# u, n and w transposed into two 64-row halves, with counts taken on VectorE

## The chip, the cores and the metric

The kernel runs on one core of one Trainium2 chip. The metric is the device time of one execution in microseconds (us). TensorE is PE in the profile, VectorE is DVE, ScalarE is ACT, GpSimd is POOL, SyncE (which issues most DMAs) is SP.

## What is computed

For each of 8 images the reference embeds 784 patches (layer norm, two products, silu), adds 77 text tokens, and runs one attention block and one feed-forward block on them. Because the 784 patch tokens occur three times in the sequence, the kernel computes each once and weights it by three. Per image it works on 861 tokens of 64 values, kept as 7 tiles of 123 tokens. Cut to what the change touches:

```
u = layernorm(h);  n = layernorm(u) * gamma + beta         # 861 x 64
q, k, v = n @ W_qkv.T;  gate = sigmoid(u @ W_gate.T + b_gate)
attention of 8 heads of 32, out * gate @ W_final, residual -> h2
w = layernorm(h2)
weights = w @ wr + br                                       # one number per token
hidden = gelu(w @ w1 + b1);  y = hidden @ w2 + b2
the 1190 tokens with the largest weights (of 2429) get y * weight added; all get + w + h2
```

Whether a token is among the largest is found by counting, for each of the 861 tokens, how many have a larger weight; a patch token counts three times.

## The kernel before, in words

Every engine has its own program, ordered by hand; semaphores tie them together. A prologue prepares image 0; then come 8 iterations (`first`, six times `steady`, `last`) of 14 steps; an epilogue finishes the last image. Step s treats one of two head quads and one of 7 key tiles. At each step there are four `scores` (one for each head): PE writes 123 x 861 scores into a PSUM slot (L1490, L1492), DVE takes the maximum (L1044), ACT writes the exponentials and their sum (L843) and so frees the slot. Behind the four scores PE runs `attend` of the step before (L1504). There are three PSUM slots, used in turn; PE's next job waits until the slot's former user has drained it.

All other products are jobs hung between these scores at fixed places (step, head): `NEXT_JOBS` for the next image, `OWN_JOBS` for this one, `FFN_JOBS` for the image before. Each takes a slot in the same turn. The ones that matter here:

- A8 and A9 transpose u and n (7 transposes each, L1375, at (8,0) and (8,2)), C1 transposes w (at (3,2)). They leave 64 rows, plus one row of ones for biases and zeros up to 96 rows. ACT copies each out of PSUM in two pieces (`evict`, L704).
- `project` (L1381) makes q0, k0 (at (9,0), (9,2)), q1, k1 (at (0,2), (1,0)), g0, g1 (at (6,2), (7,0)), C2 (the weights, at (4,0)), C3, C4 (hidden, at (4,2), (5,2)): the 861 columns go through as 512 and 349, one after the other. An f32 product is two instructions in the trace.
- `values` (L1477) makes v1 and v0 (at (7,2), (11,0)), 7 products each.
- C7 (`count_heavier`, L1539, at (8,2)) sums 7 comparison tiles into one row of counts, ACT copies the row out, C8 (L1548, at (10,0)) transposes it back to tokens, and `candidates` on DVE (at (10,1)) takes it from there. POOL's `find_edge`, DVE's `tied_tokens` (12,3), PE's C6 (13,0) and DVE's `selection` (13,0) follow.
- The comparison tiles are made by `compare` on DVE (L1100): two at (5,2) and one each at (6,0), (6,2), (7,0), (7,2), (8,0).
- n is found from u by DVE (statistics at (7,2), centring at (7,3)) and POOL (`finish_norm`).
- POOL's order in an iteration: norm of x, half of the table gathers, norm of w, base, text sum, norm of y, patch scales, `gelu_arg` 0 and 1 (three elementwise operations each on 128 x 861), norm of u, norm of n, `find_edge`, hub, the other gathers, three `finish`.

Of the kernel before, what the change touches and what calls it, by code (L numbers as in the profile page):

```python
# [56 lines left out]
FIRST = BANK - KA  # L57
SPARE = D - DH
# [5 lines left out]
NEXT_JOBS = {(2, 0): ["A4"], (3, 1): ["A5"], (4, 3): ["A6"], (6, 0): ["A7"], (8, 0): ["A8"], (8, 2): ["A9"],  # L64
# [3 lines left out]
            (8, 2): ["C7"], (9, 2): ["C5"], (10, 0): ["C8"], (13, 0): ["C6"]}  # L68


def body_jobs(nxt, prev):
# [3 lines left out]
    for s in range(STEPS):  # L75
        for h in range(HQ):
# [7 lines left out]
    "prologue": ["W5", "W6", "P1", "P2", "W7", "P3", "A4", "A5", "W1", "W2", "W3", "W4", "A6", "A7",  # L84
                 "A8", "A9", "q0", "k0", "v0", "A1", "A2", "A3"],
# [3 lines left out]
    "epilogue": ["F", "C1", "C2", "C3", "C4", "C2b", "C7", "C8", "C5", "C6"],  # L89
# [30 lines left out]
def build(nc, x, x_txt, p, out):  # L120

    ctx = ExitStack()
    with ctx:
# [16 lines left out]
        copies = sb("copies", [128, 1], BF16)  # L140
# [6 lines left out]
        col = sb("col", [128, 12])  # L147
# [29 lines left out]
        st = {k: sb(f"st_{k}", [128, T, 6]) for k in ("p", "x", "y", "u", "n", "w")}  # L177
        mv = {k: sb(f"mv_{k}", [128, T, 2]) for k in ("p", "x", "y", "u", "n", "w")}
# [12 lines left out]
        uT = sb("uT", [KP, NU])  # L191
        nT = sb("nT", [KP, NU])
# [12 lines left out]
        raw_qkv = e_flat[:, 0:6 * D].rearrange("p (k n) -> p k n", k=6)  # L205
        raw_gate = e_flat[:, 6 * D:8 * D].rearrange("p (k n) -> p k n", k=2)
        raw_final = e_flat[0:D, 8 * D:8 * D + INNER]
        qkv_t = e_flat[0:D, 1024:1024 + 3 * INNER]
# [13 lines left out]
        wT = sb("wT", [KP, NU])  # L222
# [5 lines left out]
        less = [sb(f"less{t}", [P, NU], BF16)[:, :] for t in range(T)]  # L228
# [56 lines left out]
        less_ready = sem("less_ready")  # L285
# [92 lines left out]
        NTW_SP, NTW_ACT, NW = 14, 5, 15  # L378
# [5 lines left out]
        def _(sp):  # L384
# [35 lines left out]
            for n, name in enumerate(("L0_attn_ln_gamma", "L0_attn_ln_beta"), 4):  # L420
                load_w(col[0:D, n:n + 1], column(p[name]), True)
# [73 lines left out]
        def _(pool):  # L495
# [9 lines left out]
            for count in (base_ready, cand_ready, out_ready, stored, take_ready):  # L505
# [8 lines left out]
            step(pool.memset(copies[:, :], 3.0))  # L514
            step(pool.memset(neg_half[:, :], -0.5))
# [7 lines left out]
            step(pool.affine_select(out=copies[:, :], in_=copies[:, :], compare_op=ALU.is_gt, fill=1.0,  # L523
                                     base=PI, pattern=[[0, 1]], channel_multiplier=-1))
# [118 lines left out]
            def prologue():  # L643
# [8 lines left out]
                finish_norm("n", 0, n2, P, n_ready)  # L652
# [4 lines left out]
            def iteration(body, b, nxt, prev):  # L657
# [18 lines left out]
                if nxt:  # L676
                    finish_norm("u", b + 1, u, P, u_ready)
                    finish_norm("n", b + 1, n2, P, n_ready)
# [21 lines left out]
        def _(act):  # L700
# [11 lines left out]
            def fill_rows():  # L712

                act.wait_ge(fill_ready, 1)
                for tile, n in ((x2T, NI), (uT, NU), (nT, NU), (wT, NU)):
                    chain(copy(tile[D:KP, :], zeros7[D:KP, 0:1].to_broadcast([KP - D, n])))
                chain(copy(pnT[FC:FC + 1, 1, :], ones[FC:FC + 1, 0:1].to_broadcast([1, NI])))
                chain.sync()
                for tile, n in ((x2T, NI), (uT, NU), (nT, NU), (wT, NU)):
                    chain(copy(tile[D:D + 1, :], ones[D:D + 1, 0:1].to_broadcast([1, n])))  # L720
# [23 lines left out]
            def qkv_gate_weights():  # L744
# [6 lines left out]
                chain(copy(wroute[0:D + 1, :], col[0:D + 1, 7:8].to_broadcast([D + 1, P])))  # L751
                j = Job("prologue", "W1", 0)
                j.wait_filled(act)
                chain(copy(qkv_t[:, :], j.tile[0:D, 0:3 * INNER]))
                chain.sync()

                chain(act.activation(col[0:D, 6:7], col[0:D, 4:5], ACT.Copy, scale=float(DH) ** -0.5))
                chain.sync()
                chain(act.activation(wqkv[0:D, 0:INNER], qkv_t[:, 0:INNER], ACT.Copy, scale=col[0:D, 6:7]))
                j.drain(act.activation(wqkv[0:D, INNER:3 * INNER], qkv_t[:, INNER:3 * INNER], ACT.Copy,  # L760
                                       scale=col[0:D, 4:5]))
                j = Job("prologue", "W2", 0)
                j.wait_filled(act)
                j.drain(copy(wgate[0:D, :], j.tile[0:D, 0:INNER]))
# [926 lines left out]
```

## Time and profile before

| | |
|---|---|
| Runs | 1117.95, 1118.22, 1123.91 us (median 1118.22) |
| Profiled execution | 1124.43 us; its span 1121.9 us |
| Prologue to the first score | 108.7 us |
| First iteration to last iteration | from 108.7 to about 1060 us |
| Epilogue | from about 1061 us to the end |

"Busy" is time in which an engine had an instruction running. The chain of waits follows the last instruction back to what released it; only time that stands on it set the end. PEclk and "clock" are the granted share of TensorE's full clock.

### The profile page before, as it was taken

The page shows a single profiled execution, that of the slowest core. Times are in us where ns is not written, and L with a number is a line of the kernel's source. Part 1 is how long each engine was busy: PE and PEld are TensorE (multiplying, and loading weights), DVE is VectorE, ACT ScalarE, POOL GpSimd, SP SyncE. Part 2 cuts the span into 40 slices and gives each one's busy share as a digit, 9 for nine tenths or more (in the row PEclk, how much of TensorE's full clock was granted, in tenths as well). Part 3 has the DMA queues.
Part 4 walks back from the last instruction along what each step waited for, and adds up shares of the span by engine and source line. Part 5 has one row for each costly group of instructions (what it writes and reads, how often), then busy time and mean ns, then how long its engine had stood idle before and what let it go on. Part 6 is the DMA issues. An engine that isn't in the chain of part 4 may idle for free.

```text
span 1121.9 us, 17671 instructions
## 1 busy us (share of the span) xinstructions
PE 963.5 (86%) x5720; PEld 454.4 (40%) x5720; DVE 756.8 (67%) x1735; ACT 667.7 (60%) x1244; POOL 495.3 (44%) x522
## 2 busy tenths in 40 slices
PE   1527999999999999999999999999999999989754
PEld 1415343443444444444444344443443344434232
DVE  6230786679657885789567866788577966767624
ACT  5113677666666677577656667567766665656510
POOL 6844624165147621855068513764076605130230
PEclk9997999999989999999989999999999998999955
DMA  2103202110212002300222012300212021200000
GB/s 49 24 7 72 59 1 55 38 40 1 46 31 76 1 7 58 80 6 0 49 46 56 0 29 44 78 1 0 58 43 51 0 47 37 61 1 2 18 5 22
DMA packets 52794, 36.41 MB, mean 32 GB/s; under 512 B 39980, under 2 KB 48665, under 8 KB 52761
## 3 DMA queue, kind: packets, MB, share of 16 engines
q1 hardware_dynamic: 46100, 32.58, 12.1%
q0 software_dynamic: 4896, 3.05, 1.8%
q10 hardware_dynamic: 1764, 0.37, 0.2%
q8 instruction: 17, 0.28, 0.1%
q14 instruction: 17, 0.13, 0.0%
HBM read 9.65 MB, written 4.97 MB: 13 GB/s over the span
## 4 chain that ended last, share of the span: by engine, by line
PE 56%; DVE 21%; issue 11%; POOL 6%; ACT 4%; POOLq 1%; DVEq 0%; DMA 0%; ACTq 0%
PE slot L1490 21%; DVE negmax L1044 11%; PE o_acc L1504 10%; PE slot L1388 9%; PE slot L1381 7%; ACT e_flat L843 3%; POOL rows_flat L556 2%; PE slot L1375 2%; DVE less L1100 2%; PE slot L1477 2%; PE slot L1539 2%; DVE st_p L980 1%; DVE x2T L1015 1%; ACT pn_flat L788 1%; PE slot L1530 1%
## 5 line engine op out<-in xcount | busy, mean ns | idle before, releaser
L1044 DVE TENSOR_REDUCE negmax<-slot 123x1 f32<-123x861 f32 x448 | 464.5, 1049 | 238.4 <-PE slot L1492 234.6
L843 ACT ACTIVATE e_flat<-slot,negmax 123x861 f32<-123x861 f32 x448 | 436.7, 976 | 304.1 <-DVE negmax L1044 301.1
L1490 PE MATMUL slot<-k,q 64*123 64x430 f32 x896 | 422.3, 571 | 31.7 <-ACT e_flat L843 29.7
L1492 PE MATMUL slot<-k,q 64*123 64x431 f32 x896 | 423.0, 572 | 0.0
L1490 PEld LDWEIGHTS slot<-k,q 64*123 64x123 f32 x896 | 137.1, 184 | 226.8 <-issue 104.5
L1504 PE MATMUL o_acc<-e_flat,vs 123*32 123x349 f32 (+1 forms) x1792 | 188.6, 538 | 3.5 <-DVE vs L1061 2.5
L556 POOL DMA_INDIRECT rows_flat<-in_L_txt_tables,ids_now x153 | 152.0, 993 | 52.0 <-issue 48.0
L1492 PEld LDWEIGHTS slot<-k,q 64*123 64x123 f32 x896 | 137.2, 184 | 0.0
L626 POOL PARTITION_ALL_REDUCE edge<-edge x8 | 3.0, 377 | 232.6 <-issue 232.6
L1504 PEld LDWEIGHTS o_acc<-e_flat,vs 123*32 123x32 f32 x1792 | 47.7, 110 | 142.1 <-issue 133.6
L843 ACT ACTIVATION_READ_ACCUMULATOR e_flat<-slot,negmax 123x1 f32 x448 | 86.6, 193 | 0.0
L1381 PE MATMUL slot<-nT,wqkv 96*128 96x349 f32 (+1 forms) x128 | 57.0, 572 | 6.0 <-ACT e_flat L843 4.9
L1061 DVE TENSOR_TENSOR vs<-v,rden 123x128 f32<-123x128 f32 x112 | 43.9, 392 | 3.8
L1100 DVE TENSOR_SCALAR less<-route,w_tok 123x861 bf16<-123x861 f32 x56 | 45.9, 837 | 0.2 <-DVEq L1094 0.2
L1388 PE MATMUL slot<-wp,x2T 96*112 96x64 f32 x224 | 27.8, 281 | 17.5 <-DVE x2T L1015 13.3
L1388 PE MATMUL slot<-w,pnT 96*112 96x64 f32 x252 | 37.1, 325 | 5.9 <-ACT e_flat L843 4.9
L1388 PEld LDWEIGHTS slot<-w,pnT 96*112 96x112 f32 x252 | 35.6, 235 | 11.1 <-ACT e_flat L843 9.1
L1381 PEld LDWEIGHTS slot<-nT,wqkv 96*128 96x128 f32 x128 | 22.9, 198 | 39.4 <-issue 26.5
L1388 PEld LDWEIGHTS slot<-wp,x2T 96*112 96x112 f32 x224 | 25.7, 194 | 27.3 <-DVE x2T L1015 13.7
L1375 PE MATMUL slot<-ident,x 112*64 112x112 f32 (+1 forms) x168 | 23.1, 282 | 13.2 <-POOL x L595 13.2
L1381 PE MATMUL slot<-wT,wh 96*128 96x512 f32 (+1 forms) x64 | 28.6, 575 | 6.1 <-ACT e_flat L843 6.1
L788 ACT ACTIVATE pn_flat<-patches,neg_mean_rstd,rstd_p 112x192 f32<-112x192 f32 x63 | 30.7, 538 | 2.3 <-POOL neg_mean_rstd L588 2.3
(215 smaller groups left out, 1222.8 us busy)
## 6 DMA issues: line engine op xcount, KB each, us to landing
q<-qn SPq DMA_DIRECT2D x128, 107.6 KB, 2.2
patches<-in_x SPq DMA_DIRECT2D x114, 49.0 KB
k<-kn SPq DMA_DIRECT2D x64, 53.9 KB, 2.0
k<-kn SPq DMA_DIRECT2D x64, 53.8 KB, 2.0
out<-o_c SPq DMA_DIRECT2D x16, 196.0 KB
rows_flat<-in_L_txt_tables,ids_now POOLq DMA_INDIRECT x153
out<-o_c SPq DMA_DIRECT2D x8, 215.2 KB
patches<-in_x ACTq DMA_DIRECT2D x6, 49.0 KB
```

The costliest lines, as they stand in the source:

```text
L556: pool.indirect_dma_start(out=rows[:, n, :], out_offset=None, in_=p["L0_txt_tables"].rearrange("n r d -> (n r) d"), in_offset=bass.Indirec ...
L788: ins = act.activation(pn[:, t, :].rearrange("p (f x) -> p f x", x=PS), patch_tile(t), ACT.Identity, scale=rstd["p"][0:PI, t:t + 1], bias= ...
L843: j.drain(act.activation(e[:, s % 2, h, :, :], j.tile[0:P, FIRST:FIRST + NU].rearrange("p (t q) -> p t q", t=T), ACT.Exp, bias=negmax[:, s ...
L1044: dve.tensor_reduce(out=negmax[:, s % 2, h:h + 1], in_=j.tile[0:P, FIRST:FIRST + NU], axis=AX.X, op=ALU.max, negate=True).then_inc(negmax_ ...
L1061: dve.tensor_tensor(vs[:, r, :, :], v[g][:, t, :].rearrange("p (h d) -> p h d", h=HQ), rden[:, r, :].unsqueeze(2).to_broadcast([P, HQ, DH] ...
L1100: dve.tensor_scalar(less[t], route[:, :], w_tok[:, t:t + 1], None, ALU.is_lt).then_inc(less_ready, 1)
L1375: ins = pe.transpose(j.tile[0:cols, a:a + parts], src(t), ident[0:parts, 0:parts])
L1381: ins = pe.matmul(j.tile[0:rows_, a:z], weights, xT[:, a:z], start=True, stop=True)
L1388: ins = pe.matmul(j.tile[0:parts, t * D:t * D + D], xT[:, t * parts:(t + 1) * parts], weights, start=(i == 0), stop=(i == len(pairs) - 1))
L1490: pe.matmul(j.tile[0:P, FIRST:BANK], q2[g][0:HALF, h, cols], k2[g][0:HALF, h, 0:KA], start=True, stop=True)
L1492: j.fill(pe.matmul(j.tile[0:P, BANK:BANK + KB], q2[g][HALF:128, h, cols], k2[g][HALF:128, h, :], start=True, stop=True))
L1504: ins = pe.matmul(o_acc[DH * h:DH * h + DH, a:z], vs[:, r, h, :], e[:, r, h, :, :].rearrange("p t q -> p (t q)")[:, a:z], start=(t == 0), ...
```

## The change

u, n and w are transposed two token tiles at a time (123 x 128 to 128 x 123): partitions 0 to 63 hold one tile, 64 to 127 the next one. Four transposes make 492 columns of both halves; the pairs start at tiles 0, 3, 5 and 1 (`PAIRS`), so that tile 1 stands in both halves. The weights stand twice, in partitions 0 to 63 and 64 to 127. A `project` is then two products of 430 and 431 columns, one on each half of the rows, as `scores` already are; `values` is four products on the lower half and three on the upper. Biases, gamma and beta move into ACT's evictions; u and n share one PSUM job. n is found from u's variance alone, on POOL. The counts are made by DVE itself, with an accumulating comparison; C7, C8 and ACT's copy of the counts fall away, and `candidates`, `tied_tokens`, C6 and `selection` come earlier.

```diff
-NEXT_JOBS = {..., (8, 0): ["A8"], (8, 2): ["A9"],
+NEXT_JOBS = {..., (8, 2): ["A8"],
-            (8, 2): ["C7"], (9, 2): ["C5"], (10, 0): ["C8"], (13, 0): ["C6"]}
+            (9, 2): ["C5"], (11, 3): ["C6"]}
...
-            load_w(raw_qkv[:, :, :], p["L0_attn_W_qkv"].rearrange("(k r) n -> r k n", r=128))
-            load_w(raw_gate[:, :, :], p["L0_attn_W_gate"].rearrange("(k r) n -> r k n", r=128))
+            for n in range(2):
+                load_w(raw_qkv[:, :, n, :], p["L0_attn_W_qkv"].rearrange("(k r) n -> r k n", r=128))
+                load_w(raw_gate[:, :, n, :], p["L0_attn_W_gate"].rearrange("(k r) n -> r k n", r=128))
...
+            step(pool.memset(copies[:, :].rearrange("p (t q) -> p t q", t=T)[:, :, PI:P], 1.0))
-            for tile in (wp1, wp2, wqkv, wgate, wroute, wh):
+            for tile in (wp1, wp2):
                 step(pool.memset(tile[D:KP, :], 0.0))
...
+            def norm_again(b):
+                chain(pool.tensor_tensor(ve["n"][0:P, :], mv["u"][0:P, :, 1], rstd["u"][0:P, :], ALU.mult))
+                chain.sync()
+                chain(pool.tensor_tensor(ve["n"][0:P, :], ve["n"][0:P, :], rstd["u"][0:P, :], ALU.mult))
+                chain.sync()
+                chain(pool.tensor_scalar(ve["n"][0:P, :], ve["n"][0:P, :], EPS, None, ALU.add))
+                chain.sync()
+                chain(pool.tensor_tensor(rstd["n"][0:P, :], ve["n"][0:P, :], neg_half[0:P, :], ALU.pow))
+                chain.sync()
+                pool.wait_ge(u_ready, b + 1)
+                pool.tensor_tensor(n2[:, :, :], u[:, :, :],
+                                   rstd["n"][0:P, :].unsqueeze(2).to_broadcast([P, T, D]), ALU.mult).then_inc(n_ready, 1)
...
                 if nxt:
                     make_hub(b + 1)
+                    if prev:
+                        Job(body, "C5", b).wait_drained(pool)
                     gather(b + 2, range(0, NS // 2))
...
+            def evict_hub(body, b):
+                j = Job(body, "A8", b)
+                j.wait_filled(act)
+                chain(act.activation(nT[:, :], j.tile[:, BANK:BANK + HU], ACT.Identity, scale=col[:, 4:5], bias=col[:, 5:6]))
+                j.drain(copy(uT[:, :], j.tile[:, 0:HU]))
...
-                    dve.tensor_scalar(less[t], route[:, :], w_tok[:, t:t + 1], None, ALU.is_lt).then_inc(less_ready, 1)
+                    chain.sync()
+                    chain(dve.scalar_tensor_tensor(out=heavier[:, :], in0=route[:, :], scalar=w_tok[:, t:t + 1],
+                                                   in1=copies[0:P, :], op0=ALU.is_gt, op1=ALU.mult,
+                                                   accum_out=heavier_cnt[:, t:t + 1]))
...
-                            if at == (7, 2):
-                                n_stats(b + 1)
-                            if at == (7, 3):
-                                n_center(b + 1)
...
-                            if at == (10, 1):
-                                candidates(body, b, b - 1)
-                            if at == (12, 3):
+                            if at == (8, 1):
+                                candidates()
+                            if at == (11, 2):
                                 tied_tokens(b - 1)
-                            if at == (13, 0):
+                            if at == (11, 3):
                                 selection(body, b, b - 1)
...
+            def half_transposes(j, first, src):
+                for k in range(HT):
+                    a = PAIRS[k]
+                    ins = pe.transpose(j.tile[:, first + k * P:first + (k + 1) * P],
+                                       src[:, a:a + 2, :].rearrange("p t d -> p (t d)"), ident[0:P, 0:P])
+                return ins
+
             def project(j, rows_, weights, xT):
-                for a, z in pieces(NU):
-                    ins = pe.matmul(j.tile[0:rows_, a:z], weights, xT[:, a:z], start=True, stop=True)
-                j.fill(ins)
+                pe.matmul(j.tile[0:rows_, FIRST:BANK], weights[0:HALF, :], xT[0:HALF, 0:KA], start=True, stop=True)
+                j.fill(pe.matmul(j.tile[0:rows_, BANK:BANK + KB], weights[HALF:128, :], xT[HALF:128, CUT:HU],
+                                 start=True, stop=True))
...
+            def hub_transposes(body, c, b):
                 pe.wait_ge(u_ready, b + 1)
                 pe.wait_ge(n_ready, b + 1)
-                transposes(job(body, "A9", c), lambda t: n2[:, t, :], P, D)
+                j = job(body, "A8", c)
+                settle(pe)
+                half_transposes(j, 0, u)
+                j.fill(half_transposes(j, BANK, n2))
...
-                for t in range(T):
-                    ins = pe.matmul(j.tile[0:P, t * 128:(t + 1) * 128], nT[:, t * P:(t + 1) * P], wqkv[:, a:a + 128],
-                                    start=True, stop=True)
+                for k in range(HT):
+                    ins = pe.matmul(j.tile[0:P, k * 128:(k + 1) * 128], nT[0:HALF, k * P:(k + 1) * P],
+                                    wqkv[0:HALF, a:a + 128], start=True, stop=True)
+                    if k:
+                        ins = pe.matmul(j.tile[0:P, BANK + (k - 1) * 128:BANK + k * 128], nT[HALF:128, k * P:(k + 1) * P],
+                                        wqkv[HALF:128, a:a + 128], start=True, stop=True)
                 j.fill(ins)
```

## Rows read from the trace of the kernel before

**Rows 1.** The page: busy time of each engine, and the chain's shares by engine.
```profile
PE 963.5 (86%) x5720; PEld 454.4 (40%) x5720; DVE 756.8 (67%) x1735; ACT 667.7 (60%) x1244; POOL 495.3 (44%) x522
PE 56%; DVE 21%; issue 11%; POOL 6%; ACT 4%; POOLq 1%; DVEq 0%; DMA 0%; ACTq 0%
```
**Rows 2.** Windows of one steady iteration: length, busy of PE, PEld, DVE, ACT, POOL, clock.
```profile
382.00:505.00 123.00, 115.72 (x711) 52.85 (x713) 93.12 (x211) 82.86 (x156) 62.33 (x63) 1.00 0.15 35
```
**Rows 3.** Chain of waits, 360 to 490 us, jobs and scores on PE: start, us, what.
```profile
364.89 0.86 PE slot L1375 x7
...
408.53 2.64 PE slot L1539 x14
...
415.46 1.64 PE slot L1381 x4
417.10 0.55 PE slot L1490
417.66 0.35 PE slot L1490
418.02 0.35 PE slot L1490
418.38 0.35 PE slot L1490
...
426.82 0.84 PE slot L1548 x7
...
433.72 1.72 PE slot L1477 x14
```
**Rows 4.** Chain of waits, the same window, steps 5 and 6, on DVE.
```profile
383.37 1.64 DVE x2T L1015
...
385.28 1.90 DVE less L1100 x2
```
**Rows 5.** Groups by line and shape: busy, mean ns of one, idle before.
```profile
L1044 DVE TENSOR_REDUCE negmax<-slot 123x1 f32<-123x861 f32 x448 | 464.5, 1049 | 238.4 <-PE slot L1492 234.6 <-DVE w_tok L1092 0.8
L843 ACT ACTIVATE e_flat<-slot,negmax 123x861 f32<-123x861 f32 x448 | 436.7, 976 | 304.1 <-DVE negmax L1044 301.1 <-issue 2.4
...
L843 ACT ACTIVATION_READ_ACCUMULATOR e_flat<-slot,negmax 123x1 f32 x448 | 86.6, 193 | 0.0
...
L1150 DVE SCALAR_TENSOR_TENSOR rows_flat<-rows_flat,hz 128x861 f32<-128x861 f32 x8 | 8.4, 1048 | 0.0
```
**Rows 6.** Single lines (L1015, L1100, L618): durations in ns, smallest/median/largest.
```profile
L1015 DVE SCALAR_TENSOR_TENSOR x2T<-x2T,zT x8: 955/1983/1985, 69.6 to 873.8; 64x784 f32<-64x784 f32 x8
L1100 DVE TENSOR_SCALAR less<-route,w_tok x56: 650/661/2392, 261.4 to 1094.4; 123x861 bf16<-123x861 f32 x56
L618 POOL TENSOR_SCALAR pn_flat<-pn_flat x8: 924/2102/2109, 260.7 to 1088.5; 128x861 f32<-128x861 f32 x8
```
**Rows 7.** Timeline of POOL, 400 to 412 us: start, us, what.
```profile
407.09 0.93 POOL L595 TENSOR_TENSOR x<-x,rstd_n 123x448 f32<-123x448 f32 x1
```
**Rows 8.** Chain of waits, the prologue.
```profile
12.94 0.74 POOL wqkv L528
...
78.24 0.94 POOL u L595
...
83.31 0.94 POOL x L595
84.39 1.62 PE slot L1375 x7
...
87.08 5.90 PE slot L1381 x8
```
**Rows 9.** Chain of waits, the epilogue.
```profile
1079.70 7.68 PE slot L1381 x12
...
1088.58 6.53 DVE less L1100 x7
...
1095.15 4.90 PE slot L1539 x14
```

More of the change, by code:

```diff
@@ L57 @@
 FIRST = BANK - KA
+HT = 4
+HU = HT * P
+CUT = KA - (T - HT) * P
+PAIRS = (0, 3, 5, 1)
+ORDER = [*PAIRS, *[a + 1 for a in PAIRS[1:]]]
+PLACE = [ORDER.index(t) for t in range(T)]
 SPARE = D - DH
 LOG3 = float(np.log(3.0)) / SPARE
-NEXT_JOBS = {(2, 0): ["A4"], (3, 1): ["A5"], (4, 3): ["A6"], (6, 0): ["A7"], (8, 0): ["A8"], (8, 2): ["A9"],
+NEXT_JOBS = {(2, 0): ["A4"], (3, 1): ["A5"], (4, 3): ["A6"], (6, 0): ["A7"], (8, 2): ["A8"],
              (9, 0): ["q0"], (9, 2): ["k0"], (11, 0): ["v0"], (11, 2): ["A1"], (12, 0): ["A2"], (13, 1): ["A3"]}
@@ L225, in build @@
         w_tok = sb("w_tok", [P, T])
-        less = [sb(f"less{t}", [P, NU], BF16)[:, :] for t in range(T)]
+        heavier = sb("heavier", [P, NU], BF16)
+        heavier_cnt = sb("heavier_cnt", [P, T])
         above_cnt = sb("above_cnt", [P, T])
@@ L714, in fill_rows @@
                 act.wait_ge(fill_ready, 1)
[L715 to L716 removed]
+                chain(copy(x2T[D:KP, :], zeros7[D:KP, 0:1].to_broadcast([KP - D, NI])))
                 chain(copy(pnT[FC:FC + 1, 1, :], ones[FC:FC + 1, 0:1].to_broadcast([1, NI])))
                 chain.sync()
[L719 to L720 removed]
+                chain(copy(x2T[D:D + 1, :], ones[D:D + 1, 0:1].to_broadcast([1, NI])))
                 chain.sync()
@@ L850, in gelu_z @@
                 wait(act, gelu_ready, 2 * b)
-                j.drain(copy(hz[g][:, :], j.tile[:, 0:NU]))
+                j.drain(act.activation(hz[g][:, :], j.tile[:, FIRST:FIRST + NU], ACT.Identity, bias=col[:, 12 + g:13 + g]))
             def gelu_tanh(b, g):
@@ L1353, in epilogue @@
                 gelu_product(b, 1)
-                candidates(body, b, b)
+                candidates()
                 ffn_output(body, b, b)
@@ L1510, in output_projection @@
                 pe.wait_ge(o_drained, 2 * (b + 1))
-                token_major(job(body, "F", c), P, [(og[g][:, :], wfinal[:, g, :]) for g in range(2)])
+                token_major(job(body, "F", c), P, [(og[g][:, :], wfinal[:, g, :]) for g in range(2)], PLACE)
             def w_transposes(body, c, b):
                 pe.wait_ge(w_ready, b + 1)
-                transposes(job(body, "C1", c), lambda t: w[:, t, :], P, D)
+                j = job(body, "C1", c)
+                settle(pe)
+                j.fill(half_transposes(j, 0, w))
             def routing(body, c):
@@ L1529, in route_transposes @@
                 for t in range(T):
-                    ins = pe.transpose(j.tile[0:P, t:t + 1], route[0:1, t * P:(t + 1) * P], ident[0:1, 0:1])
-                j.fill(ins)
-            def count_heavier(body, c, b):
-                pe.wait_ge(less_ready, T * (b + 1))
-                j = job(body, "C7", c)
-                for a, z in pieces(NU):
-                    for t in range(T):
-                        ins = pe.matmul(j.tile[0:1, a:z], copies[0:P, :], less[t][:, a:z], start=(t == 0), stop=(t == T - 1))
-                j.fill(ins)
-            def count_transposes(body, c):
-                Job(body, "C7", c).wait_drained(pe)
-                j = job(body, "C8", c)
-                settle(pe)
-                for t in range(T):
-                    ins = pe.transpose(j.tile[0:P, t:t + 1], route[0:1, t * P:(t + 1) * P], ident[0:1, 0:1])
+                    a = PLACE[t] * P
+                    ins = pe.transpose(j.tile[0:P, t:t + 1], route[0:1, a:a + P], ident[0:1, 0:1])
                 j.fill(ins)
@@ L1552, in ffn_out @@
                 pe.wait_ge(gelu_ready, 2 * (b + 1))
-                token_major(job(body, "C5", c), P, [(hT[g][:, :], wy[:, g, :]) for g in range(2)])
+                token_major(job(body, "C5", c), P, [(hT[g][:, :], wy[:, g, :]) for g in range(2)], PLACE)
             def count_ties(body, c, b):
```

168 lines of the change are left out of this document (65 added, 103 removed).

## The prediction

> **What bounds the kernel now.** I read the page first: PE is busy 86% of the span, DVE 67%, ACT 60%, and PE holds 56% of the chain that ended last against 21% for DVE [rows 1]. The windows by iteration say that this is no average over unlike parts: a steady iteration of 123 us has 115.7 us of PE at full clock, 93 of DVE and 83 of ACT [rows 2]. Then the chain of waits over one whole turn of the loop, 360 to 490 us. It has two kinds of stretches. From step 7 to step 11, and again in steps 0 to 4, it stays on PE from job to job [rows 3]. In steps 5 and 6 it runs over DVE, which is busy without a gap there: the silu product, two comparisons, the maxima [rows 4]. Where neither is full, the three slots bind: a score (0.90 on the chain [rows 3]), its maximum (1.05) and its exponential (0.98, with the sum's read 1.07 [rows 5]) take, with the handovers, some 3.2 us until the slot is free, 1.06 us for each use of a slot.
>
> So time that leaves PE counts in the first kind of stretch, and time added to DVE counts in the second. The change does both.
>
> **The change part by part: PE.** *Projections.* Nine in a steady iteration; five stand on the chain (q0, k0, q1, k1, C2; 1.50 to 1.71 us, one shown at 1.64), while C3, C4, g0, g1 lie in the DVE stretch and I count them at nothing: DVE's maxima and comparisons hide them, and with that cover gone each would give what the others give. Afterwards a projection has the form of a score: two products of 430 and 431 columns on the two halves of the rows. A score behind another one takes 0.35 + 0.35 us on the chain, one behind another kind of job 0.55 + 0.35; its second half never shows, so it runs beside the first [rows 3]. A projection follows a score, hence 0.7, at worst 0.97. It saves 0.67 to 0.94, and the score behind it up to 0.2 more. I take 0.9, by the nearest row (score behind score): 5 x 0.9 = 4.5.
>
> *Values.* 14 instructions in 1.72 us are 0.123 us each [rows 3]; 4 pairs of two passes make 8 x 0.123 = 0.98. Two jobs save 2 x 0.74 = 1.5 (0 if the weights of the two halves load one behind the other, 1.9 at best).
>
> *Transposes.* Seven take 0.86 us [rows 3], so four take 0.49 and eight 0.98. C1 saves 0.37; A9 (0.85, on the chain) becomes the eight of u and n, +0.13; A8 lay beside DVE. Together 0.2.
>
> *Counts.* C7 (2.64) and C8 (0.84), both on the chain [rows 3]: 3.5. ACT's copy of the counts goes too, and A8, A9 and C1 are copied by three instructions instead of six; ACT holds 4% of the chain [rows 1], so this counts at nothing.
>
> The sum is 4.5 + 1.5 + 0.2 + 3.5 = 9.7 us of PE in a steady iteration. Not all arrives: with shorter jobs the slots come nearer. In the stretch from C7 to C8, 408.5 to 427.7, the work shrinks from 19 to some 14 us, while its 12 slot uses need 12 x 1.06 = 12.7. I take 70%, 6.8 us (ends: half and all).
>
> **DVE.** A comparison becomes an operation with two inputs and an accumulated sum. Before, its median is 0.66 us, and 0.95 where two follow each other beside POOL [rows 4, 6]. DVE's operation with two f32 inputs over 861 columns takes 1.05 [rows 5]. No row shows DVE writing out an accumulator; below it is free, above it is ACT's 0.19 [rows 5]; I take 0.1. That is 1.15 against some 0.85, +0.3. Two inputs bring a second cost: the silu product takes 0.96 alone and 1.98 beside POOL's `gelu_arg`, POOL's own 0.92 becomes 2.10 [rows 6]. One of the two waits for the other. The Trainium skill has the same rule (SBUF — State Buffer, "Who interferes with whom": a VectorE instruction with two inputs in SBUF contends with a GpSimd instruction that reads SBUF, and whoever comes first keeps the port for the whole instruction). The trace agrees, as the 0.96 and 1.98 show. The five comparisons of (5,2) to (7,0) fall among POOL's six `gelu_arg` operations and the norm of u. Each can wait 0 to 1 us; I take two such waits. So 5 x 0.3 + 2 = 3.5 us more in the stretch that DVE binds (1.5 to 6.5). The comparisons at (7,2) and (8,0) lie in PE's stretch, where DVE also loses n's statistics and centring: nothing.
>
> **Moved steps.** `candidates` at (8,1) puts three small operations between maxima; POOL finds the edge some steps sooner, so `tied_tokens` and C6 at (11,2) and (11,3) find it ready. POOL's new wait for C5 has `gather`, 9 indirect DMAs, and the three `finish` behind it; C5 is drained at (9,2), where POOL before had to wait for the counts of (10,1) anyway. Nothing.
>
> **One steady iteration:** -6.8 + 3.5 = -3.3; six of them -20. The first one has no feed-forward jobs: four projections and two values, 5.0 x 0.7 = -3.5. The last has q1, k1, C2, v1, C1, C7, C8, 7.3 x 0.7 - 3.5 = -1.6.
>
> **Prologue.** POOL's fills for the spare weight rows (0.74 for the largest [rows 8]) go and a wider `copies` comes: -1.1. From u to n it is 84.25 - 79.18 = 5.1 us [rows 8]; without DVE's moments some 3.7: -1.4. Eight transposes and two full evictions against seven and two half ones: +0.4. q0 and k0 (5.90 [rows 8]) and v0, 7.5 us together, shrink to about 4, whereupon ACT's three copies are late next: -3. SP's six further loads and the doubled weight transposes lie beside the text gathers, for which PE waits far longer: nothing. Sum -5.
>
> **Epilogue.** Four transposes for seven and one copy: -1. Three projections of 7.68 [rows 9] halve, with starts, to 4.3: -3.4. The comparisons go from 6.53 to some 9.5: +3. C7 (4.90), the copy and C8 (0.9 each) go, -6.9, but before the candidates DVE now has its five gelu operations, 4.8 us, which ran beside C7. Sum -3.5.
>
> **Total:** -20 - 3.5 - 1.6 - 5 - 3.5 = -34 us. The profiled execution took 1124.4 (span 1121.9), so 1090; the median of the runs lies 6.2 lower, so 1084.
>
> **The rivals.** *All of PE's time arrives, and POOL lies out of the comparisons' way:* -9.7 + 1.5 = -8.2 for a steady iteration, -49; with -6, -5 and -8.5 for the rest -68: 1050. For it: the stretches on PE are long and ACT and DVE idle there. Against: the slot turn of 3.2 us.
>
> *The accumulating comparison runs at half rate.* Then it takes 2.0 us instead of 1.15: +0.85 x 5 in seven iterations, +30, and +6 in the epilogue: 1120, no gain. For it: before, no DVE operation accumulates; against: the same form without a sum runs at full rate [rows 5]. The Trainium skill (Vector Engine (DVE) Microarchitecture Reference, section 7, "Points that are easy to get wrong") says that this shape with two SBUF sources that aren't bf16 halves throughput, since no port is left for the accumulator. No row here shows one with an accumulator.
>
> *n comes too late (slower).* PE's job at (8,2) now waits for u and n both; scores, `attend`, q0 are queued behind it, and DVE and ACT behind those. n was ready at 408.0 [rows 7], C7 ended at 411.2. Afterwards n could be ready 1.4 earlier, and PE comes at some 411 (earlier by v1's 0.7, later by DVE's 3.5). POOL can thus lose 4.4 us to comparisons that hold the port; from there on PE stops. Seven comparisons of 2 us would cost POOL up to 14, some 6.5 us of stop on average beside DVE's own +4.3: +7.5 a steady iteration, 1155. Against it: at 1.15 us POOL loses some 4 at most.
>
> *The halves run one behind the other:* projections and values save nothing; -34 + 37: 1121. The scores speak against it [rows 3].
>
> **How the numbers follow.** Forecast 0.65 (its own range 1064 to 1104), all arrives 0.17, half rate 0.10, n late 0.05, no concurrency 0.03. The range 1048 to 1114 reaches over the second case and a part of the third; it takes in the ends of 50 and 100% and of 1.5 to 6.5 us. A measurement of this kernel can't tell less than about 0.5% (5.6 us) from no change. Faster by more than that: 0.65 + 0.17 and a third of the half-rate and no-concurrency cases, 0.85; slower 0.09; within it 0.06.
>
> **What would show it.** The projections at 0.7 to 0.97 us on the chain, L1490's 0.35 behind them; comparisons of 1.15 us, stretched to about 2 where POOL reads; steps 5 and 6 longer, steps 7 to 11 shorter by some 5 us; the first score near 104 us. Comparisons of 1.9 us alone, or PE idle ahead of the transposes of u with POOL's n as releaser, would show it wrong.

## The result and the profile after

The changed kernel takes 1092.71 us (median of 4 runs, 1091.97 to 1093.91); the kernel before, on the same chip, 1121.07 (1117.95 to 1124.3). The ratio is 0.9765, with the interval [0.9734, 0.9797]. The forecast was 1084, its own range 1064 to 1104. So the sum held to 8.7 us. Its terms held much less well, as the steps show.

The page after, busy time and the chain's shares, answers to [rows 1]:

```profile
PE 853.9 (78%) x5476; PEld 399.7 (37%) x5476; DVE 768.5 (70%) x1671; ACT 646.7 (59%) x1203; POOL 515.8 (47%) x534
...
PE 41%; DVE 28%; issue 16%; ACT 9%; POOL 3%; POOLq 1%; DVEq 0%; DMA 0%; ACTq 0%
```

PE lost 110 us of busy time, the span 30.5. The window of one steady iteration (same columns as [rows 2]):

```profile
373.06:494.50 121.44, 104.10 (x681) 47.20 (x683) 92.70 (x200) 80.13 (x149) 62.65 (x61) 0.96 0.15 35
```

PE's work shrank by 11.6 us here and the iteration by 1.6. The clock, 1.00 in the iteration of [rows 2], is 0.96.

To see where the rest went I cut each iteration at the starts of `attend`, which stands once in each step, behind its scores; a step ends where its own `attend` starts. The table below is worked out from the timelines of PE and the windows between these starts. "Step" is the length of a step, a mean over the six steady iterations, in us. "Half" is the time in it at PE's lower level (1.2 GHz, clock 0.50), which is 2 x (1 - clock) x length.

```
        before         after          e1             e10            e12
step    step   half    step   half    step   half    step   half    step   half
0       7.62   0.47    8.69   1.28    7.70   0.05    7.47   0.00    7.33   0.00
1       9.87   0.00   10.31   1.00    9.89   0.00   10.05   0.00   10.22   0.00
2       6.57   0.00    6.57   0.00    6.57   0.00    6.56   0.00    6.57   0.00
3       8.13   0.00    7.68   0.00    7.84   0.00    8.43   0.69    8.43   0.81
4      10.49   0.00   10.54   0.07   10.47   0.10   10.61   0.44   10.58   0.51
5       7.78   0.00    7.41   1.04    7.26   0.47    7.02   0.00    7.17   0.42
6       8.89   0.00   13.15   6.27   10.06   2.84    8.19   0.00    8.19   0.00
7       8.98   0.00    8.48   0.00    8.55   0.00    8.25   0.00    8.40   0.00
8      10.17   0.00    8.54   0.00    9.39   0.00    8.32   0.00    8.31   0.00
9      11.37   0.00   10.75   0.00   10.55   0.00   16.16   8.64   10.75   0.00
10      6.90   0.00    5.76   0.00    6.89   0.00    6.87   0.97    5.75   0.00
11      8.40   0.00    9.29   0.00    8.05   0.00    8.73   0.00    9.40   0.00
12      6.60   0.00    6.52   0.00    6.59   0.00    8.01   0.00    7.83   0.00
13     11.28   4.05    7.77   0.00   10.57   2.39    7.77   0.00    7.77   0.00
sum   123.04   4.52  121.44   9.66  120.38   5.85  122.45  10.75  116.72   1.74
```

Steps 7 to 10 gave back 3.9 us and step 13 another 3.5. Step 6 took 4.3, and steps 0 to 4 took 1.1 in spite of three shorter projections. The six iterations come to -9.6 us, the prologue (to the first `attend`; -6.1 to the first score, 108.7 to 102.6) to -7.0, the first iteration to -2.7, the last (to its last `attend`) to -5.1, the epilogue to -6.2. The columns e1, e10 and e12 belong to experiments below; steps of the other experiments, where named, are means of the same kind.

Step 6 is the place to read closely. Windows of step 6, then of single microseconds in it (columns as in [rows 2]):

```profile
373.06:385.59 12.53, 9.66 (x52) 4.58 (x50) 11.77 (x26) 6.67 (x13) 9.83 (x5) 0.73 0.00 1
...
377.00:378.00 1.00, 0.16 (x2) 0.02 (x1) 1.00 (x3) 0.00 (x0) 1.00 (x1) 1.00 0.00 0
378.00:379.00 1.00, 0.00 (x0) 0.00 (x0) 1.00 (x2) 0.10 (x1) 1.00 (x1) 0.61 0.00 0
379.00:380.00 1.00, 0.00 (x0) 0.00 (x0) 1.00 (x2) 1.00 (x3) 0.91 (x2) 0.50 0.00 0
380.00:381.00 1.00, 0.97 (x4) 0.51 (x6) 1.00 (x1) 1.00 (x3) 0.92 (x2) 0.50 0.00 0
...
384.00:385.00 1.00, 1.00 (x4) 0.62 (x4) 1.00 (x7) 0.64 (x2) 0.00 (x0) 0.50 0.03 8
385.00:386.00 1.00, 1.00 (x8) 0.16 (x8) 0.86 (x10) 1.00 (x3) 0.00 (x0) 0.97 0.00 0
```

PE stands still for 2.9 us, from 377.2 to 380.0 (2.9 to 3.8 us in the six iterations). While it does, its clock falls to 0.50, and stays there until 385. What ends the gap is in PE's timeline (idle before it and its releaser in brackets):

```profile
380.03 1.07 PE L1500 MATMUL slot<-k,q 64*123 64x430 f32 x1 [2.87 <-ACT e_flat L862]
```

DVE is full all that time, and this is what it does:

```profile
373.14 0.95 DVE L1028 SCALAR_TENSOR_TENSOR x2T<-x2T,zT 64x784 f32<-64x784 f32 x1
374.02 1.10 DVE L1107 SCALAR_TENSOR_TENSOR heavier<-route,w_tok,copies 123x861 bf16<-123x861 f32 x1
375.06 0.07 DVE L1107 DVE_READ_ACCUMULATOR heavier<-route,w_tok,copies 123x1 f32 x1
375.23 2.67 DVE L1107 SCALAR_TENSOR_TENSOR heavier<-route,w_tok,copies 123x861 bf16<-123x861 f32 x1
...
377.83 2.00 DVE L1050 TENSOR_REDUCE negmax<-slot 123x1 f32<-123x861 f32 x2
```

POOL's timeline in the same stretch:

```profile
373.20 3.78 POOL L641 TENSOR_TENSOR pn_flat<-pn_flat,hz 128x861 f32<-128x861 f32 x1
376.94 2.43 POOL L637 TENSOR_TENSOR rows_flat<-hz 128x861 f32<-128x861 f32 x1
```

A comparison alone takes 1.10 us and its accumulator read 0.07. The second one meets POOL's product and takes 2.67, and POOL's product takes 3.78. Two maxima wait behind it, the exponentials behind them, the slots behind these, and PE behind the slots. So a comparison that meets POOL shows in three places: on DVE, in PE's gap, and in some 6 us at half clock behind the gap.

### The profile page after: what moved, and what is told of

Read it like the earlier page. It is cut to its first block, busy times and chain, and to the rows that moved or that the text cites. A ratio compares the mean times of both kernels' runs of the same rounds, so it can differ in the third digit from the quotient of the medians.

```text
span 1091.4 us, 17046 instructions
## 1 busy us (share of the span) xinstructions
PE 853.9 (78%) x5476; PEld 399.7 (37%) x5476; DVE 768.5 (70%) x1671; ACT 646.7 (59%) x1203; POOL 515.8 (47%) x534
## 4 chain that ended last, share of the span: by engine, by line
PE 41%; DVE 28%; issue 16%; ACT 9%; POOL 3%; POOLq 1%; DVEq 0%; DMA 0%; ACTq 0%
PE slot L1500 17%; DVE negmax L1050 15%; PE o_acc L1514 9%; PE slot L1399 9%; ACT e_flat L862 6%; DVE heavier L1107 4%; PE slot L1390 2%; ACT pn_flat L799 2%; PE slot L1377 1%; DVE x2T L1028 1%; POOL rows_flat L563 1%; DVE st_p L993 1%; DVE st_y L993 1%; DVE pn_flat L1158 1%; PE slot L1543 1%
## 5 line engine op out<-in xcount | busy, mean ns | idle before, releaser
L1500 PEld LDWEIGHTS slot<-k,q 64*123 64x123 f32 x896 | 142.8, 187 | 302.1 <-ACT e_flat L862 167.6
L1514 PE MATMUL o_acc<-e_flat,vs 123*32 123x349 f32 (+1 forms) x1792 | 192.5, 547 | 8.5 <-DVE og L1073 7.1
L1502 PEld LDWEIGHTS slot<-k,q 64*123 64x123 f32 x896 | 142.7, 187 | 0.0
L1107 DVE SCALAR_TENSOR_TENSOR heavier<-route,w_tok,copies 123x861 bf16<-123x861 f32 x56 | 81.4, 1453 | 1.2 <-DVEq L1100 0.2
L585 POOL TENSOR_SCALAR ve_x<-mv_x 112x7 f32<-112x7 f32 x8 | 4.8, 604 | 123.2 <-DVE mv_x L999 123.1
L1390 PE MATMUL slot<-nT,wqkv 64*128 64x430 f32 x64 | 32.1, 587 | 13.6 <-ACT e_flat L862 12.2
L659 POOL TENSOR_TENSOR o_c<-ys,take 123x448 f32<-123x448 f32 x21 | 19.7, 937 | 37.1 <-DVE take L1152 35.9
L1399 PE MATMUL slot<-wy,pn_flat 128*123 128x64 f32 x112 | 23.3, 292 | 16.8 <-DVE rows_flat L1158 15.9
L1399 PEld LDWEIGHTS slot<-w,pnT 96*112 96x112 f32 x252 | 30.4, 206 | 5.8 <-issue 4.4
L1399 PE MATMUL slot<-w,pnT 96*112 96x64 f32 x252 | 31.7, 293 | 1.0 <-ACT pnT L728 1.0
```

The source lines that it names most:

```text
L1107: chain(dve.scalar_tensor_tensor(out=heavier[:, :], in0=route[:, :], scalar=w_tok[:, t:t + 1], in1=copies[0:P, :], op0=ALU.is_gt, op1=ALU. ...
L1390: pe.matmul(j.tile[0:rows_, FIRST:BANK], weights[0:HALF, :], xT[0:HALF, 0:KA], start=True, stop=True)
L1399: ins = pe.matmul(j.tile[0:parts, t * D:t * D + D], xT[:, a:a + parts], weights, start=(i == 0), stop=(i == len(pairs) - 1))
L1500: pe.matmul(j.tile[0:P, FIRST:BANK], q2[g][0:HALF, h, cols], k2[g][0:HALF, h, 0:KA], start=True, stop=True)
L1502: j.fill(pe.matmul(j.tile[0:P, BANK:BANK + KB], q2[g][HALF:128, h, cols], k2[g][HALF:128, h, :], start=True, stop=True))
L1514: ins = pe.matmul(o_acc[DH * h:DH * h + DH, a:z], vs[:, r, h, :], e[:, r, h, :, :].rearrange("p t q -> p (t q)")[:, a:z], start=(t == 0), ...
```

## The experiments

Times in brackets are the lowest and highest run; each ratio is to the kernel before, run on the same chip.

**e1: the halves alone.** The counting of the kernel before (comparison tiles, C7, ACT's copy, C8, selection at (13,0)) put into the changed kernel:

```diff
-            (9, 2): ["C5"], (11, 3): ["C6"]}
+            (8, 2): ["C7"], (9, 2): ["C5"], (10, 0): ["C8"], (13, 0): ["C6"]}
-                    chain(dve.scalar_tensor_tensor(out=heavier[:, :], ..., accum_out=heavier_cnt[:, t:t + 1]))
+                    dve.tensor_scalar(less[t], route[:, :], w_tok[:, t:t + 1], None, ALU.is_lt).then_inc(less_ready, 1)
```

> The changed kernel with the counting of before: comparison tiles, C7 and C8 on PE, candidates at (10,1), selection at (13,0); the halves, the duplicated weights and n on POOL stay. Theory (the two-input comparisons collide with POOL in steps 5 and 6, and the earlier selection is what shortens step 13): step 6 of a steady iteration falls from 13.15 us to about 8.9, steps 8 to 10 gain some 3 us from C7 and C8, step 13 goes back up by some 3.5 and step 11 down by 0.9; in all 1095 to 1103 us. Rival (step 6 is long for another reason, such as PE's lower clock or POOL's new order): step 6 stays above 12 us, and the kernel takes 1110 us or more.

Measured: 1085.17 us (1083.48 to 1089.15), 0.9695 [0.9658, 0.9731]. That is below both ranges: step 13 grew by 2.8 us over the changed kernel (3.5 expected), but step 0 also shrank, by 1.0. The halves alone are better than the whole change; the counting on DVE and the earlier selection together cost 7.5 us. With the selection at the same late place (e3 below, 1097.0, against 1085.2 here) the counting alone costs 12 by the medians and 1.3 us an iteration by the steps. Step 6 still grows to 10.06 from 8.89 before the change, with 2.8 us at half clock, though the comparisons are those of before: the halves, with n on POOL, already let the clock fall there.

**e2: a comparison with one input.** Two instructions (784 patch columns, 77 text columns), the factor three applied later to 7 values:

```diff
-                    chain(dve.scalar_tensor_tensor(out=heavier[:, :], in0=route[:, :], ..., in1=copies[0:P, :], ...))
+                    chain(dve.tensor_scalar(h3[:, :, 0:PI], r3[:, :, 0:PI], w_tok[:, t:t + 1], 0.0, ALU.is_gt, ALU.add,
+                                            accum_out=heavier_cnt[:, t:t + 1]))
+                    chain.sync()
+                    chain(dve.tensor_scalar(h3[:, :, PI:P], r3[:, :, PI:P], ..., accum_out=heavier_text[:, t:t + 1]))
```

> The comparison with one SBUF input instead of two: an accumulating compare over the 784 patch columns and one over the 77 text columns, their counts put together as 3 x + y afterwards. Theory (POOL collision): a tile costs 0.9 + 0.15 + two reads of 0.08, no single one is stretched, POOL's gelu_arg goes back to about 2 us each; step 6 falls from 13.15 to 9 or 9.5 us; 1062 to 1070 us in all. Rival (the accumulating form itself, or DVE's load, is what costs): step 6 stays above 12 us and the time within 5 us of 1092.7.

Measured: 1081.48 us (1080.61 to 1082.05), 0.9664 [0.9629, 0.9699]. Groups by shape, first of the changed kernel, then of e2 (busy, mean ns of one, idle before):

```profile
L1107 DVE SCALAR_TENSOR_TENSOR heavier<-route,w_tok,copies 123x861 bf16<-123x861 f32 x56 | 81.4, 1453 | 1.2 <-DVEq L1100 0.2
L641 POOL TENSOR_TENSOR pn_flat<-pn_flat,hz 128x861 f32<-128x861 f32 x8 | 23.0, 2870 | 0.7
...
L1107 DVE DVE_READ_ACCUMULATOR heavier<-route,w_tok,copies 123x1 f32 x56 | 4.4, 79 | 0.0
```

```profile
L1110 DVE TENSOR_SCALAR_CACHE_REDUCE heavier<-route,w_tok 123x784 bf16<-123x784 f32 x56 | 57.2, 1022 | 1.3 <-DVEq L1101 0.2
L1113 DVE TENSOR_SCALAR_CACHE_REDUCE heavier<-route,w_tok 123x77 bf16<-123x77 f32 x56 | 16.6, 296 | 2.0
L642 POOL TENSOR_TENSOR pn_flat<-pn_flat,hz 128x861 f32<-128x861 f32 x8 | 16.0, 2004 | 0.7
```

With one input the collision is gone: the comparison is 1.02 + 0.30 each time, and POOL's product 2.00 instead of 2.87. Step 6 falls from 13.15 to 11.14, 2.0 us net of each comparison's own growth by 0.3. But 11.14 is above the expected 9 to 9.5 and the time above 1070. PE's gap in step 6 is still 2.0 us, and the clock says what it costs: in the two iterations in which it stayed at 1.00 the step took 10.27 us, in the four in which it fell, for 3.4 or 6.8 us, 11.05 to 12.14. Step 9 also has 2.7 us at half clock now.

**e3: the selection late.** The changed kernel with `tied_tokens` at (12,3), C6 and `selection` at (13,0), as before the change:

```diff
-            (9, 2): ["C5"], (11, 3): ["C6"]}
+            (9, 2): ["C5"], (13, 0): ["C6"]}
```

> The changed kernel with tied_tokens, C6 and selection at their old places (12,3) and (13,0). Theory (the earlier selection makes step 13 short): step 13 from 7.8 to about 11 us, step 11 from 9.3 to 8.4; +2.6 us in each of seven iterations, 1105 to 1112 us. Rival (step 13 is short because PE comes to it with less work): step 13 stays below 9 us, the time within 5 us of 1092.7.

Measured: 1097.01 us (1093.8 to 1101.33), 0.9802 [0.9754, 0.9849]. Step 13 grows by 2.5 (1.9 us of it at half clock), step 11 shrinks by 0.55, and step 0 by 1.24. The time is 4.3 us above the changed kernel: less than expected, and within the rival's 5 us, though step 13 follows the theory, because step 0's gain was not foreseen. By the steps the move is worth only 0.3 us an iteration (121.44 to 121.72). Most of the rest is the epilogue's out projection, which the move does not touch: it ran at half clock here, 6.06 us against 3.23.

**e4: the loop written out** six times for every engine:

```diff
-            with eng.Fori(1, B - 1) as b:
+            for b in range(1, B - 1):
                 iteration("steady", b, True, True)
```

> The changed kernel with its six steady iterations written out one after the other, no loop on any engine. Theory (DVE's turn of the loop, idle 2.8 to 3.1 us ahead of the third maximum of step 0, now stands on the path): that idle time goes, step 0 falls from 8.7 to about 7.3 us, 1081 to 1087 us in all. Rival (step 0 is longer through the queries' and keys' DMAs or PE's clock): step 0 and the time stay as they are; the longer program may cost a little.

Measured: 1082.15 us (1081.45 to 1082.97), 0.9671 [0.9636, 0.9706]; step 0 is 6.90 instead of 8.69. In the changed kernel DVE stops at the loop's turn on its own. By the order of the scores it stops ahead of the first two maxima of step 0, not of the third, as the expectation has it (timeline of DVE, idle before it in brackets; and the group of all maxima, as in [rows 5]):

```profile
324.68 2.02 DVE L1050 TENSOR_REDUCE negmax<-slot 123x1 f32<-123x861 f32 x2 [3.06 <-issue]
...
L1050 DVE TENSOR_REDUCE negmax<-slot 123x1 f32<-123x861 f32 x448 | 462.7, 1048 | 205.6 <-PE slot L1502 188.5 <-issue 14.3 <-DVE w_tok L1098 0.8
```

The stop stands at all five turns (14.3 us in all), and in e4's trace it is gone. In the first steady iteration, which no turn precedes, step 0 takes 6.91 us with the loop too; in the five others it takes 8.4 to 9.8. Before the change no such stop stood ahead of a maximum, and with the selection back at (13,0), in e3, there is none. What makes it was not isolated: the page's instruction queue q14 rose from 17 packets to 41 with the change, but e3 has 41 too.

**e5 and e6: PE's work given back.** The products of q1, k1 and C2 (steps 0 to 4), and in e6 those of q0 and k0 (step 9), are issued twice. In e5 these are 24 jobs, not 23 as the expectation has it (96 more PE instructions, four to a job), so 17.3 us of PE in all; in e6 16 jobs, 11.5 us:

```diff
+                for _ in range(turns - 1):
+                    pe.matmul(j.tile[0:rows_, FIRST:BANK], weights[0:HALF, :], xT[0:HALF, 0:KA], start=True, stop=True)
+                    pe.matmul(j.tile[0:rows_, BANK:BANK + KB], weights[HALF:128, :], xT[HALF:128, CUT:HU], start=True, stop=True)
```

> The changed kernel with the products of q1, k1 and C2 (steps 0, 1 and 4) issued twice into the same place: 0.72 us more of PE for each, 23 jobs, 16.5 us in all. Theory (in steps 0 to 4 a slot's turn and DVE bind, so that PE's savings there never arrived): steps 0, 1 and 4 stay within 0.3 us, the time within 5 us of 1092.7. Rival (PE's time arrives there at 70%, as the prediction had it): 1104 us or more, each of the three steps 0.5 to 1.4 us longer.

> The same for q0 and k0 (step 9; 16 jobs with the prologue's, 11.5 us in all). Theory (step 9 is bound by PE, so a job's time counts there): step 9 from 10.75 to about 11.9 us, 1100 to 1104 us in all. Rival (the slots' turn binds there too): step 9 within 0.3 us, the time within 4 us of 1092.7.

Measured: e5 1100.07 us (1098.21 to 1101.16), 0.9809 [0.9767, 0.9851], between its theory and its rival; e6 1103.28 (1102.62 to 1105.6), 0.9849 [0.9807, 0.9891]. Against the changed kernel e5 costs 5 us by the ratios and 7 by the medians, 28 to 43% of what was added; e6 9.4 to 10.6, 82 to 92%. These shares of the whole time mislead, for e6's profiled run is longer by 2.8 us in the prologue, with two of the 16 jobs, and by 2.6 in the last iteration and the epilogue, with none. The steps say more. In e6 step 9 grew by 0.73 us in five of the six iterations, half of the 1.44 added. The score ahead of C5 tells how, in the changed kernel and in e6 (timeline of PE):

```profile
407.66 0.62 PE L1500 MATMUL slot<-k,q 64*123 64x430 f32 x1 [1.01 <-ACT e_flat L862]
...
410.86 0.62 PE L1503 MATMUL slot<-k,q 64*123 64x430 f32 x1 [0.29 <-ACT e_flat L862]
```

The second q0 only filled PE's wait for a slot, 1.01 us to 0.29; the second k0 came through in full. In e5 step 0 grew by 1.0 and step 4 by 0.4, step 1 shrank by 0.5: 1.0 of the 2.16 added, and not within the 0.3 that the theory gave to each. Nearly half of that is clock: in the first steady iteration, with the clock at 1.00 in these steps of both kernels, it is 0.3 of 2.16. So PE's time counts by half in step 9 and by less in steps 0 to 4. One of e5's numbers pointed on: step 6 got shorter by 1.0 us, with 4.0 us at half clock instead of 6.3, though PE had more to do ahead of it.

**e7, e8, e9: combinations.** e7 is e2 with the loop written out. e8 is e1 with `tied_tokens` at (11,3), C6 and `selection` at (12,0). e9 is e8 with the loop written out.

> One-input comparisons and no loop together. Theory (the loop's turn stood on the path only where DVE's idle time of 2.8 us showed, mostly in the changed kernel itself): step 0 from 7.4 to 6.9, 1076 to 1079 us. Rival (the gain of the unrolled kernel, 10.6 us, came from something that adds up): 1071 us.

> The halves with the counting of before on PE, but tied_tokens at (11,3) and C6 and selection at (12,0) instead of (12,3) and (13,0). Theory (the place of the selection is worth 2.5 us in step 13, whichever engine counts): step 13 from 10.6 to about 7.8 us, steps 11 and 12 up by 0.6, 1070 to 1078 us. Rival (step 13 is short only because C7 and C8 are gone): step 13 stays above 9.5 us, 1083 us or more; or DVE waits for the edge at (11,3) and step 11 takes what step 13 gives.

> The halves with the counts on PE as before, the selection at step 12, and the loop written out for every engine. Theory (the turn of DVE's loop stands on the chain at step 0): step 0 falls from 7.78 to the 6.9 us of the kernel that was unrolled with the counts on DVE, 0.9 us in each of six iterations: 1079.5 - 5 = 1073 to 1076. Rival (what is taken from one step comes back in the next, as when one input and unrolling did not add up): 1078 to 1081.

Measured: e7 1080.84 us (1071.61 to 1082.83), 0.9621 [0.9558, 0.9683]; e8 1079.51 (1078.79 to 1082.44), 0.9635 [0.9592, 0.9678]; e9 1085.13 (1078.56 to 1090.3), 0.9684 [0.9616, 0.9752]. e7 adds almost nothing to e2: e2's step 0 was already 7.41. e8 is 5.7 us below e1, but that is not the selection alone: its steady iterations are 0.35 us shorter each (step 13 by 2.8, against step 12 longer by 1.4 and step 7 by 0.7), as in e3; the profiled runs' other 7 us stand mostly in prologue and epilogue, which the move does not touch. e9's theory fell: step 0 was 7.78 in e8 and 7.87 here, and the time is no better. In e8 DVE waits for PE at the turn (2.19 us), not on its own, so there was nothing to gain.

**e10, e11: the comparisons moved** (e2's form) from steps 5 to 8 to (7,0), (7,2), (8,0), (8,3), (9,0), (9,2), (10,0), candidates to (10,1), the selection to (12,0); e11 with the loop written out.

> Counts on DVE with one input, but the seven comparisons at steps 7 to 10 (one each, from (7,0) to (10,0)) where PE holds the chain, candidates at (10,1), tied tokens at (11,3), C6 and selection at (12,0). Theory (DVE's time counts in steps 5 and 6 because DVE binds there, and is nearly free where PE binds): step 6 falls from 11.14 to 8.9 or less, steps 7 to 10 together grow by 1 us at most: 1069 to 1076. Rival (1.3 us more on DVE counts wherever it stands, since the three slots leave no slack): step 6 falls, but steps 7 to 10 give it back: 1079 to 1086.

> The same with the loop written out. Theory: 3 to 6 us below it where its step 0 is above 7.7, no difference where it is 7 already. Rival (gains give themselves back in the next step): within 2 us of it.

Measured: e10 1099.91 us (1095.38 to 1103.97), 0.9828 [0.9767, 0.9888]; e11 1095.33 (1090.95 to 1097.65), 0.9782 [0.9724, 0.9839]. Steps 6, 7 and 8 fell to 8.2 to 8.3, as the theory had it, and step 9 grew to 16.16, against it, so that e10 is above both ranges. e11 is 4.6 us below e10 with overlapping intervals, which decides nothing between its theory and its rival. The windows of e10's step 9 and in it tell how the step grew:

```profile
396.87:412.86 15.99, 13.69 (x68) 8.33 (x69) 10.56 (x22) 7.56 (x14) 0.00 (x0) 0.74 0.12 28
...
401.00:402.00 1.00, 0.00 (x0) 0.00 (x0) 1.00 (x3) 0.00 (x0) 0.00 (x0) 1.00 0.00 0
402.00:403.00 1.00, 0.00 (x0) 0.00 (x0) 0.99 (x3) 0.93 (x2) 0.00 (x0) 1.00 0.00 0
...
405.00:406.00 1.00, 1.00 (x7) 1.00 (x7) 1.00 (x2) 0.69 (x3) 0.00 (x0) 0.50 0.75 165
```

PE idles for 2.3 us, from 400.9 to 403.2: its next score needs the slot of the step's first score, whose maximum came behind a comparison and a gelu product on DVE. Behind the gap most of C5's 28 products, the longest PE job of the step, and k0 run at 0.50. The gap and the fall are in all six iterations.

**e12: the same work, with a shorter gap.** The four later comparisons at (9,1), (9,2), (9,3), (10,1), beside `attend` and C5's 28 products, and the candidates at (10,2); the first two of them, against e10:

```diff
-                            if at == (8, 3):
+                            if at == (9, 1):
                                 compare(b - 1, range(3, 4))
-                            if at == (9, 0):
+                            if at == (9, 2):
                                 compare(b - 1, range(4, 5))
...
```

> As e10, but the four later comparisons stand where PE has other work to run meanwhile: (9,1) and (10,1) beside attend, (9,2) beside the 28 products of C5, and (9,3); candidates at (10,2). In e10 PE stood idle 2.3 us at the turn from step 8 to 9, behind two comparisons, pick_ids and two gelu products on DVE, and ran at the half clock (0.50) from 404 to 414 us; over six iterations 8.6 us at the half clock in step 9. Theory (what is missing is the half clock after PE's idle gaps): without that gap step 9 is at 10.7 to 11.5 instead of 16.2, steps 6 to 8 stay at 8.2 to 8.3 each, the granted clock is 1.00 in steps 6 to 10: 5 us less in each of six iterations, 1064 to 1073. Rival (DVE's load itself is what lengthens step 9, the clock only follows): step 9 stays above 13, and the time between 1083 and 1097.

Measured: 1063.1 us (1058.77 to 1065.69), 0.9491 [0.9445, 0.9537]. Step 9 of e12, to be read beside the first line above:

```profile
393.21:403.97 10.76, 9.74 (x68) 5.47 (x69) 9.40 (x18) 7.16 (x14) 0.00 (x0) 1.00 0.18 41
```

The same 68 instructions of PE, at a clock of 1.00 instead of 0.74, in 10.76 us instead of 15.99. The operations of DVE are the same in number and form as in e10; only the places of four comparisons and of the candidates differ, and the kernel is 37 us faster, a little more than expected. PE's gap in step 9 is 1.0 us instead of 2.3, and the clock stays at 1.00 in all six iterations, so the rival (DVE's load itself) is out. Steps 9 and 10 together lose 6.5 us an iteration: half of e10's 9.6 us at half clock is 4.8, and the rest, 1.7, is near the 1.3 by which the gap shrank. This is the best version, 5.1% below the kernel before.

## Why the prediction was right, and where it was not

**The time.** The likeliest case came: faster, by 28 us where 34 were forecast. That it came so near was in part luck: in the profiled runs the six steady iterations gave 9.6 us where 20 were forecast, the other parts 21 where 13.6 were. No rival came. The half-rate comparison is out: 1.10 + 0.08 us alone, where that rival had 2.0. The Trainium skill (Vector Engine (DVE) Microarchitecture Reference, section 7, "Points that are easy to get wrong") says that this form with two such sources halves throughput; the 1.10 us here for 861 columns, against 1.05 for the form without a sum [rows 5], does not agree. "n too late" did not happen either: ahead of the transposes of u and n PE waits 0.90 us in a steady iteration, for a slot and not for POOL.

**Projections, values, transposes, counts.** The sizes were right. On the chain (start, us, what):

```profile
411.80 0.56 PE slot L1390
412.36 0.35 PE slot L1390
412.72 0.35 PE slot L1500
413.08 0.35 PE slot L1500
```

A projection stands there with 0.91 us where it had 1.64, and the score behind it takes 0.35 + 0.35 instead of 0.55 + 0.35: 0.93 saved, 0.9 forecast. So the halves run side by side. On PE's timeline v1 takes 1.13 us (0.98 forecast) and the eight transposes of u and n 1.03 (0.98).

**The 70%** is the step that was mis-sized: 9.7 us of PE were to give 6.8. e1, with the counts and the selection of before, shows what arrived. Steps 0 to 4 got 0.2 us shorter, where the prediction's terms take 3.1 from PE (q1, k1, C2, C1); steps 7 to 10 got 2.0 shorter, where they take 2.4 (q0, k0, v1, the transposes). With the counts gone as well, steps 7 to 10 gave 3.9 of 5.9. A single share for stretches with different limits was the mistake, and e6 says that even within step 9 one job counted in full and another not at all.

**The comparisons' +3.5** came out as +3.9 in the length of steps 5 and 6, and as +3.4 in DVE's busy time there (15.9 to 19.3), but by other parts than the prediction put it. Instead of two waits of 1 us, three or four of the seven comparisons were stretched, to 1.84, 2.67, 1.52 and 1.44 us against 1.11: 2.7 us an iteration. The Trainium skill's rule (SBUF — State Buffer, "Who interferes with whom": whoever comes first keeps the port for a whole instruction) held: one meeting cost DVE 1.6 us, 2.67 against 1.10, and POOL's product was lengthened as well. The ends in the two timelines above fit turns: the silu product and the first comparison end at 375.1, POOL's product, begun at 373.2, at 377.0, the second comparison at 377.9. What no term of the sum contained is PE's gap and the half clock behind it, which stretched step 6 by 0.8 to 1.9 us in e2. e10 and e12 show the size that this can take: there the same comparisons cost 5.7 us an iteration more or less by where they stand.

**Moved steps, "nothing"**, was wrong. Before, C6 took a slot at (13,0), so that A3 had to wait 0.8 us for the exponential of the score three uses ahead, in every iteration; in four of the six the clock then fell, and most of A3 ran at half clock. The windows of step 13, before (one of the four, with PE's A3 in it) and after:

```profile
326.99 4.43 PE L1388 MATMUL slot<-w,pnT 96*112 96x64 f32 x28 [0.81 <-ACT e_flat L843]
...
322.16:334.52 12.36, 11.55 (x67) 6.91 (x65) 7.02 (x21) 4.95 (x10) 9.68 (x11) 0.74 0.20 35
```

```profile
434.94:442.71 7.77, 7.77 (x62) 4.60 (x61) 4.39 (x7) 4.60 (x9) 2.61 (x3) 1.00 0.37 95
```

Step 11 grew by 0.9 and step 13 shrank by 3.5. e3 gives the move 0.55 and 2.5 of these, but with step 0's 1.24 only some 0.3 us an iteration is left, and e8 against e1 says the same. The clock was not always 1.00 in the kernel before; [rows 2] showed an iteration in which it was, and I took it for all six.

**The turn of the loop** (+1.1 in step 0) was in no term; e4 shows it: without the loop the changed kernel takes 1082 us.

**Prologue and epilogue** gave 7.0 (6.1 to the first score) and 6.2, forecast 5 and 3.5. In the epilogue the sizes were near (three projections 4.05 us on the chain, 4.3 forecast; comparisons 10.6, 9.5 forecast). What was missed is the out projection ahead of them, on the chain of the changed kernel:

```profile
1039.85 3.23 PE slot L1399 x28
...
1059.38 2.74 DVE heavier L1107 x2
```

The same 28 products took 6.06 us before, at the lower clock, and 6.06 again in e3: these 2.8 us are the clock's, not the change's. The second line is a comparison with its read that met POOL; alone it takes 1.14 there.

**What stays open.** Why less than half of PE's time arrives in steps 0 to 4: no engine is full there, and the three slots were argued; only for q0 in step 9 did e6 show them at work. Whether PE's gap alone, or also thin work ahead of it, decides the fall of the clock: a gap of 0.8 us preceded it in step 13 before in four iterations of six and not in the two others, while 1.1 us in e10's step 8 left it at 1.00 in all. What makes DVE's stop at the loop's turn is open too.

## What to carry to other kernels

When work is taken from PE, ask where PE will then stand still, and what dense work comes behind that place: the gap costs once as idle time and, where the clock falls, once more as half clock. Place the small work of another engine beside a long PE job, not between the jobs; here four moved comparisons, with the candidates behind them, were worth 37 us, more than the change itself. Read the granted clock by step and over several iterations before a sum is made, for an iteration at 1.00 does not speak for the others.

## What the runs showed of the hardware

- PE's clock fell to 0.50 in or behind gaps of 2.9 to 3.8 us (step 6) and 2.3 us (e10's step 9) in six iterations of six, of 2.0 us (e2's step 6) and 0.8 us (step 13 before) in four of six, and stayed there for 3.4 to 10 us. The Trainium skill (TensorE: Matmul & The Clock Gate, "HAM oscillation — how this bites in real kernels") tells of the same fall behind waits for a DMA; here PE waits for a slot, behind VectorE's maxima and ScalarE's exponentials.
- An accumulated sum costs DVE 0.08 us to read out. With one input the accumulating comparison, 1.02 us for 784 columns, was never stretched: all 56 took 1.01 to 1.03 us.
- ACT's eviction of 128 x 861 with a bias for each partition takes 0.97 us; without one it was 0.88:

```profile
L870 ACT ACTIVATE hz<-slot,col 128x861 f32<-128x861 f32 x16 | 15.4, 972 | 0.5 <-PE slot L1391 0.5
```
